# The gelu of a block in two halves, in two successive slots

**Profile.** How to read it: one execution, slowest core, us unless ns; L and a number is a source line. 1 busy time by engine, 2 the same in 40 slices (tenths; PEclk the granted TensorE clock), 3 DMA queues, 4 the chain that set the end, 5 groups by cost and what they waited for, 6 DMA issues and landing times.

```text
span 4070.7 us, 178955 instructions
## 1 busy us (share of the span) xinstructions
PE 3731.2 (92%) x73763; PEld 2837.5 (70%) x73763; DVE 2983.5 (73%) x8561; ACT 2900.7 (71%) x10178; POOL 2641.2 (65%) x3468
## 2 busy tenths in 40 slices
PE   6999999999999999999769999999999999999997
PEld 4777677777777777776447777777777776777775
DVE  6777777777777777776357777777777777777773
ACT  4877777777777777776227777777777777777783
POOL 5776775776776676675105766766766766776663
PEclk8999999999999999999688999999999999999997
DMA  2000000000000000000001000000000000000000
GB/s 77 13 11 22 11 6 24 14 7 24 14 6 24 12 9 15 21 9 5 2 4 29 8 11 24 9 11 22 12 11 22 11 12 21 12 12 6 6 6 13
DMA packets 109355, 59.92 MB, mean 15 GB/s; under 512 B 62343, under 2 KB 105987, under 8 KB 108548
## 3 DMA queue, kind: packets, MB, share of 16 engines
q1 hardware_dynamic: 108548, 48.47, 4.6%
HBM read 34.82 MB, written 1.05 MB: 9 GB/s over the span
## 4 chain that ended last, share of the span: by engine, by line
PE 68%; ACT 10%; DVE 9%; POOL 7%; issue 5%; DMA 0%; SPq 0%; POOLq 0%; DVEq 0%
PE b_v L557 14%; PE b_out L542 8%; PE b_t L600 7%; PE b_qk L488 6%; PE b_pt L523 5%; PE b_s L629 5%; ACT PR L703 3%; PE b_qk L490 3%; PE b_qk L489 3%; PE b_qk L576 3%; PE b_pt L517 3%; PE b_pt L502 2%; PE b_qk L588 2%; ACT GS L748 2%; PE b_s L617 2%
## 5 line engine op out<-in xcount | busy, mean ns | idle before, releaser
L703 ACT ACTIVATE PR<-b_s,BIAS,RN 128x64 f32<-128x64 f32 x3072 | 1200.8, 401 | 496.3 <-DVE BIAS L835 492.1
L395 POOL TENSOR_TENSOR QKR<-QKC,QKS 128x512 f32<-128x512 f32 x768 | 983.6, 1281 | 157.4 <-PE b_t L600 141.9
L389 POOL TENSOR_TENSOR PR<-PR,RSUM 128x256 f32<-128x256 f32 x768 | 471.4, 614 | 658.5 <-DVE RSUM L895 654.5
L557 PE MATMUL b_v<-WVO,XTF 128*32 128x128 f32 x24576 | 853.2, 277 | 1.8 <-issue 1.8
L557 PEld LDWEIGHTS b_v<-WVO,XTF 128*32 128x32 f32 x24576 | 724.1, 112 | 6.1 <-issue 3.4
L725 ACT ACTIVATE VR<-b_v 128x512 f32<-128x512 f32 x768 | 462.9, 603 | 279.8 <-PE b_v L557 279.1
L831 DVE TENSOR_REDUCE b_s<-b_s 128x4 f32<-128x256 f32 x768 | 327.3, 426 | 412.7 <-PE b_s L629 411.2
L703 ACT ACTIVATION_READ_ACCUMULATOR PR<-b_s,BIAS,RN 128x1 f32 x3072 | 612.5, 199 | 0.0
L851 DVE TENSOR_TENSOR QKC<-b_qk,TABC 128x512 f32<-128x512 f32 x768 | 531.1, 691 | 11.6 <-ACT SQ L711 10.2
L888 DVE TENSOR_REDUCE SS<-SQ 128x8 f32<-128x512 f32 x768 | 518.8, 676 | 0.0
L542 PE MATMUL b_out<-VR,PT 128*32 128x128 f32 x12096 | 505.0, 283 | 0.0
(11 more groups left out here) (149 smaller groups left out, 6855.7 us busy)
## 6 DMA issues: line engine op xcount, KB each, us to landing
WQR<-wqkv SPq DMA_DIRECT2D x48, 256.0 KB, 3.3
XS<-X SPq DMA_DIRECT2D x384, 31.8 KB
WVT<-wvt SPq DMA_DIRECT2D x12, 512.0 KB, 5.1
WO<-wo SPq DMA_DIRECT2D x12, 512.0 KB, 5.8
XS<-X SPq DMA_DIRECT2D x336, 0.2 KB
W<-w SPq DMA_DIRECT2D x12, 341.0 KB, 3.4
W<-w SPq DMA_DIRECT2D x12, 128.0 KB
y<-XO SPq DMA_DIRECT2D x1, 1024.0 KB, 5.1
```

The costliest lines, as they stand in the source:

```text
L389: pool.tensor_tensor(pr, pr, RSUM[:, s % 2, :].unsqueeze(1).unsqueeze(3).to_broadcast([P, 2, GH, WIN]), ALU.mult).then_inc(probs_ready, 1)
L395: pool.tensor_tensor(QKR[:, n % QKR_RING, :], QKC[:, n % 2, :], QKS[:, n % 2, :], ALU.add).then_inc(rot_added, 1)
L557: last = mm(VPS[i * WIN:(i + 1) * WIN, w * P:(w + 1) * P], XTF[:, T % 4, w * WIN:(w + 1) * WIN], WVO[:, i, g, :], start=True, stop=True, s ...
L703: e = A(PR[:, s % 4, :, i, :], S2[:, hh, pr * KEYS:(pr + 1) * KEYS].rearrange("p (a b) -> p a b", a=2), ACT.Exp, bias=BIAS[:, s % 2, i:i + 1],
```

**Old kernel.**

| what | value |
|---|---|
| time, median of 3 runs | 4073.4 us (4072.49 to 4091.27) |
| time of the profiled execution | 4072.5 us |
| its span | 4070.7 us |
| mean granted TensorE clock | 0.955 |
| busy share PE / DVE / ACT / POOL | 92% / 73% / 71% / 65% |
| gelu, table load before it, table load behind it (48 each) | 71.5, 61.6, 61.6 us |
| chain that ended last: PE / ACT / DVE / POOL | 68% / 10% / 9% / 7% |

**Reference program.**

```python
def ffn_layer(x, g, bln, W1, b1, W2, b2):
    mu = x.mean(-1, keepdims=True)
    var = ((x - mu) ** 2).mean(-1, keepdims=True)
    xn = (x - mu) / jnp.sqrt(var + 1e-05) * g + bln
    hg = xn @ W1 + b1
    a, gate = jnp.split(hg, 2, -1)
    return a * jax.nn.gelu(gate, approximate=False) @ W2 + b2
for i in range(DEPTH):                       # 6 layers, 2 x 1024 tokens of 128
    x = attn_layer(shift_tokens(x), Wqkv[i], q_scale[i], k_scale[i], Wo[i]) + x
    x = ffn_layer(shift_tokens(x), ln_g[i], ln_b[i], W1[i], b1[i], W2[i], b2[i]) + x
```

**Change tried.** The gelu of the first two tiles of a block stays at offset 51, that of the other two goes to offset 52. Each is preceded by a load of the gelu table and followed by a load of the common one. The semaphore that tells of gelu now counts halves; GpSimd's gate product of tile i waits for half i // 2, and its rounding of the next layer's W1 for both halves of the last block.

```diff
-                        pool.wait_ge(gelu_ready, B + 1)
+                        pool.wait_ge(gelu_ready, 2 * B + 1 + i // 2)
...
-                                pool.wait_ge(gelu_ready, h * HBLOCKS + CT * l)
+                                pool.wait_ge(gelu_ready, 2 * (h * HBLOCKS + CT * l))
...
-                b = block_at(m, GELU_AT)
-                if b is not None:
-                    act.wait_ge(fill_read, FILL[h, BLOCK * b + UP_AT + 5])
-                    gs = GS[:, :, :].rearrange("p a b -> p (a b)")
-                    A(gs, gs, ACT.Gelu).then_inc(gelu_ready, 1)
-                    act.preload_act_table_set(TABLES)
+                for half in range(2):
+                    b = block_at(m, GELU_AT + half)
+                    if b is not None:
+                        act.wait_ge(fill_read, FILL[h, BLOCK * b + UP_AT + 5])
+                        gs = GS[:, :, 2 * half * P:2 * half * P + 2 * P]
+                        A(gs, gs, ACT.Gelu).then_inc(gelu_ready, 1)
+                        act.preload_act_table_set(TABLES)
```

**Effect.** Run time stayed within half a per cent, up by 0.46%.

The changed kernel takes 4096.6 us (median of 13 runs, 4091.8 to 4102.7) against 4075.3 us for the kernel before (13 runs): a ratio of 1.0046, 95% interval 1.0032 to 1.0059. The change costs 21 us where 67 us were forecast (4140 us against the 4073.4 us of the first three runs). The profiled execution of the changed kernel took 4096.15 us, its span is 4094.3 us; ScalarE's busy time went from 2900.7 to 3036.4 us, 136 us more.

What follows compares the result with a forecast made beforehand. ScalarE was taken as the bound around the change. Longer second slot, shorter first stall and absorbing idle time were put at 1.5 us a block, 72 us over 48 blocks: 4145 us, set to 4140 us for GpSimd's hiding, range 4090 to 4190 us.

Steps and rivals of the forecast that it cites:

- Table loads and half gelu, 1.28 and 0.8 us: At offsets 51 and 52: two added table loads of 1.28 us per block, half gelu 0.8 us, each half about 3.36 us.
- ScalarE is the bound in the gelu slot and in the one behind it: Around the change ScalarE has a backlog; first slot 0.72 us less, second 3.36 us more, delaying the next exponentials.
- The loss is 1.5 us in the one block that the prediction read: Behind the second half, exponentials that started at 1048.66 would start at 1050.16: 1.5 us lost, not 2.6 us.
- the 0.59 us of idle ScalarE: ScalarE's idle time in the kernel before, behind the second slot; claimed to be all that absorbs the second half.
- The same 1.5 us in every block: The loss of 1.5 us read in one block was applied to all 48 blocks.
- 48 blocks of 1.5 us give 72 us: Whole kernel: the loss of 1.5 us per block over 48 blocks makes 72 us, giving 4145 us.
- GpSimd hides a little in some blocks: GpSimd's normalisation of the next block, in the same slots, hides a little of the loss: 4140 instead of 4145 us.
- The way to the other side, 4039 us: Second half vanishes in other engines' waits behind it; only the 0.72 us shorter stall counts, 35 us; unlikely, faster 0.10.

**Why the prediction had the sign right and the size wrong.**

The main cause of the measured outcome: the second half with its own loads does cost about 1.5 us a block, but in the kernel before the single long gelu stall lowered TensorE's clock, which cost that kernel 1.2 us a block, and the change hides this loss: the slow stretch now lies behind ScalarE's longer work. A block here is 16 slots; offset 51 is the slot with the gelu (after the change its first half), offset 52 the next one, which now has the second half, and offset 53 the one behind it. Blocks are counted where all their slots have exponentials, 42 of 48. Matmuls that compute nothing, put into the stall of the kernel before to keep TensorE busy, brought it from 4078.3 us to 4016.5 us (ratio 0.9843); the same in the stalls of the changed kernel brought that one from a ratio of 1.0046 to the kernel before to one of 1.0017 (4085.7 us). With the clock kept up in the stalls the change costs 69 us (1.7%), without it 21 us (0.46%). By block, on the mean of the two passes: 1.55 us of cost at full clock, less 1.21 us that the kernel before loses to the clock, plus 0.12 us that the changed kernel loses, are 0.46 us, 22 us in 48 blocks.

Point by point:

- *Table loads and half gelu, 1.28 and 0.8 us.* Right: 1.28 and 0.85 us. The Trainium skill, "ScalarE: Activation LUTs", section "What ACT_TABLE_LOAD costs", has the load at about 1283 ns whatever the set; the trace agrees, 61.6 us for the 48 loads ahead of the gelu, 1283 ns each.
- *ScalarE is the bound in the gelu slot and in the one behind it, so the second half delays the next exponentials in full.* Right: the slot of the second half took 3.1 to 3.4 us before and takes 6.66 us after in all 42 blocks, with ScalarE busy in 6.60 us of it in the two blocks read for it.
- *The loss is 1.5 us in the one block that the prediction read.* It was 2.1 us there (the block's period was 75.70 us before and is 77.81 us after). The sum was wrong by its own terms: 3.36 us more in the second slot, less the 0.72 us by which the first stall is shorter, less the 0.59 us of idle ScalarE that it names as all that absorbs, are 2.05 us. It came to 1.5 us by giving the slot behind the second half 3.12 us of ScalarE, where its 4.26 us before less the 0.59 us of idle time leave 3.67 us: that slot also carries the logarithm and the exponential of the norms. After the change it took 3.44 us.
- *The same 1.5 us in every block.* On the mean of all blocks with the clock kept up it was 1.55 us, and this agreement is luck: it was 1.95 us in 32 of the 42 blocks and 0.46 us in the other ten.
- *48 blocks of 1.5 us give 72 us.* This step failed. It took one block for all, and that block was one of nine among 42 in which offset 53 took no more than 4.3 us, TensorE's undisturbed work there; on the mean of the kernel before it took 5.76 us. In a block where the clock fell this slot took 5.74 us at a granted clock of 0.76, with TensorE busy all through it and ScalarE for 3.69 us, shortly after TensorE had waited 2.08 + 0.47 us for the exponentials. The idle 0.59 us of ScalarE were thus not all that absorbs the second half: behind a fallen clock, in 29 of the 42 blocks, ScalarE had more. The sum had no term for this clock loss of the kernel before, and it is the 1.2 us a block that made some 70 us into 21.
- *GpSimd hides a little in some blocks.* Some blocks do hide a part, and more than a little, but behind TensorE and VectorE: in the second block of each layer, ten of the 42, the products of the next layer's weights make offset 53 6.2 us long at full clock, and there the change costs 0.46 us. This is in the 1.55 us already, so it isn't what made the measured loss small. What GpSimd hides no run shows by itself.
- *The way to the other side, 4039 us, with the second half hidden in waits of other engines.* The second half stood in ScalarE's slot in full (3.15 us on the mean). Of the 2.16 us that came back in the next slot, 1.09 us come back with the clock kept up as well (4.64 to 3.55 us); the other half is the clock. Adding only a second pair of table loads, with no gelu between them and the first stall unchanged, cost 24 us (4098.0 us, ratio 1.0060): 2.57 us of ScalarE a block for 0.5 us, by the same exchange.

The clock itself: in the rows it fell right behind the stall, during which TensorE stood still for all but one small matmul, and it stayed at 1.00 when the stall was filled. The Trainium skill, "TensorE: Matmul & The Clock Gate", section "What's actually happening", says that the throttled state is the default and that activity releases it; by that rule a stall of TensorE can cost more than its own length, and the traces agree (0.76 and 5.74 us without filler, 1.00 and 4.27 us with it, for the same work).

**What to carry to other kernels.**

Look at the clock before a slot is taken for a typical one: compare the same slot in several blocks, by its length, its granted clock and the duration of one matmul that is always the same, and take the mean into the sum. Look too for blocks that carry other work: here every fourth one did. In this kernel a stall of TensorE had two prices, its length and, in 29 of 42 blocks, the slow work behind it. The change made another engine the bound for that slow stretch and so hid the second price, which made it look cheap without being a gain. Here the better way was to fill the stall: 13 matmuls a block that compute nothing made the kernel before 1.6% faster (ratio 0.9843, 0.9819 to 0.9868).

**What was not expected of the hardware.**

The same stall did not always lower the clock. TensorE stood still for 2.08 + 0.47 us in the block at 248 us, where the clock fell, and for 2.09 + 0.47 us in the block around 1042 us, where it stayed at 1.00; the second slot behind took 5.74 us in the one and 4.26 us in the other. In 29 of 42 blocks of the kernel before the clock fell behind the stall. The first stalls after the change are shorter, 1.45 + 0.47 us, and it still fell behind them in 18 of 42 blocks (a mean of 0.74 in the stretch from 247.15 to 253.81 us). Why one stall lowers the clock and one just as long does not, these runs leave open.
